# An adaLN block with attention and routed experts: which weight pages are cast to bf16 in DRAM, and which come as casting loads

## What was changed

One more page is cast from DRAM to DRAM at the start, behind wo's loads, so that all five late pages are; the six "pc" items of expert 7, and the wait for v_macc in front of the later conversions, are gone. The twelve "w7" items, one behind each routed tile from the second on, are now casting loads that GpSimd issues straight from the f32 weights, half a page each, where SyncE loaded halves of the bf16 pages. They wait for the last shared tile alone (p_dn at 2 * NT) and no longer for one more tile each.

```diff
-    s += [("n1", i) for i in range(4, 8)] + [("lwo", h) for h in range(8)] + [("pc", n) for n in range(4)]
+    s += [("n1", i) for i in range(4, 8)] + [("lwo", h) for h in range(8)] + [("pc", n) for n in range(5)]
...
     f = with_weights(f, loads((12, 13, 14, 15), LOW) + loads((20, 21), LOW))
-    f += [("pc", n) for n in range(4, 11)]
     f += [("ldx", 0), ("ldx", 1)] + with_weights(post_run(range(0, 3)), loads((22, 23), LOW) + loads((6, 14), UPP))
...
-    d_w16 = nc.dram_tensor("w_bf16", [11, 128, 4 * HE], BF16, kind="Internal")
+    d_w16 = nc.dram_tensor("w_bf16", [5, 128, 4 * HE], BF16, kind="Internal")
...
                 def load_late(n):
                     if n == 0:
-                        sync.wait_ge(d_pre, 11 * 16)
+                        sync.wait_ge(d_pre, 5 * 16)
                         sync.wait_ge(p_map, 4)
...
-                def load_last(n):
-
-                    sync.wait_ge(p_dn, 2 * (NT + n))
-                    cols = slice(2 * HE * (n % 2), 2 * HE * (n % 2 + 1))
-                    sync.dma_start(out=w_region(n // 2)[:, cols], in_=d_w16[5 + n // 2][:, cols]).then_inc(d_w7, 16)
...
-                def pieces(e, q):
+                def pieces(e, q, part):
 
                     if q < 4:
                         src = (dwsg, dwsu)[q // 2] if e == E else (dwgate, dwup)[q // 2][e]
-                        return src.rearrange("(h p k) n -> h p k n", h=2, k=4)[q % 2]
-                    return dwdown[e].rearrange("(c p) n -> p c n", p=128)[:, 2 * (q % 2):2 * (q % 2) + 2, :]
+                        return src.rearrange("(h p k) n -> h p k n", h=2, k=4)[q % 2][:, part, :]
+                    cs = slice(part.start // 2, part.stop // 2)
+                    return dwdown[e].rearrange("(c p) n -> p c n", p=128)[:, 2 * (q % 2):2 * (q % 2) + 2, :][:, cs, :]
 
-                def fetch(region, e, q):
+                def fetch(region, e, q, part=slice(0, 4)):
 
-                    view = "p (k n) -> p k n"
-                    dst = w_region(region).rearrange(view, k=4 if q < 4 else 2)
-                    gpsimd.dma_start(out=dst, in_=pieces(e, q)).then_inc(d_ws if e == E else d_wm[q // 2], 16)
+                    cols = slice(HE * part.start, HE * part.stop)
+                    dst = w_region(region)[:, cols].rearrange("p (k n) -> p k n", n=HE if q < 4 else 2 * HE)
+                    done = d_ws if e == E else d_w7 if e == 7 else d_wm[q // 2]
+                    gpsimd.dma_start(out=dst, in_=pieces(e, q, part)).then_inc(done, 16)
+
+                def weights_last(n):
+
+                    gpsimd.wait_ge(p_dn, 2 * NT)
+                    fetch(n // 2, 7, n // 2, slice(2 * (n % 2), 2 * (n % 2) + 2))
 
                 def convert(n):
 
-                    if n == 4:
-                        gpsimd.wait_ge(v_macc, 44)
-                    e, q = held(UPP + PLACE.get(LATE[n], LATE[n])) if n < 5 else (7, n - 5)
+                    e, q = held(UPP + PLACE.get(LATE[n], LATE[n]))
                     dst = d_w16[n].rearrange("p (k n) -> p k n", k=4 if q < 4 else 2)
-                    gpsimd.dma_start(out=dst, in_=pieces(e, q)).then_inc(d_pre, 16)
+                    gpsimd.dma_start(out=dst, in_=pieces(e, q, slice(0, 4))).then_inc(d_pre, 16)
...
+                    elif kind == "w7":
+                        weights_last(n)
```

More of the change, by code:

```diff
@@ L720, in _ @@
                         load_late(n)
-                    elif kind == "w7":
-                        load_last(n)
                 for dch in range(2):
```

## What the kernel has to compute

```python
def _L0_attn_ref(x, wq, wk_down, wv_down, wk_up, wv_up, wo):
    q = (x @ wq).reshape(Bq, Tq, N_KV, N_REP, HEAD_DIM)      # 8 heads of 128, 2 KV heads
    k = jnp.einsum('bkhl,ld->bkhd', (x @ wk_down).reshape(...), wk_up)
    v = jnp.einsum('bkhl,ld->bkhd', (x @ wv_down).reshape(...), wv_up)
    ...                                                      # causal softmax attention
    return y @ wo

def _L0_ffn_ref(x, W_g, W_gate, W_up, W_down, W_shared_gate, W_shared_up, W_shared_down):
    shared = jax.nn.silu(xf @ W_shared_gate) * (xf @ W_shared_up) @ W_shared_down
    topk_scores, topk_idx = jax.lax.top_k(jax.nn.softmax(xf @ W_g, axis=-1), 2)
    ...                                                      # combine: the scores by token and expert
    gate = jax.nn.silu(jnp.einsum('nd,edh->enh', xf, W_gate))   # 8 experts, 1024 x 512
    up = jnp.einsum('nd,edh->enh', xf, W_up)
    y = jnp.einsum('enh,ehd->end', gate * up, W_down)
    return (shared + jnp.einsum('end,ne->nd', y, combine)).reshape(B, T, D)

# layer 0 (adaln); sa, ca, ga, sb, cb, gb are the six parts of silu(c) @ wmod
h = _layernorm(x, axis=-1) * (1 + ca) + sa
x = x + ga * _L0_attn_ref(h, ...)
h = _layernorm(x, axis=-1) * (1 + cb) + sb
x = x + gb * _L0_ffn_ref(h, ...)
```

## The kernel as it stood

| | |
|---|---|
| runs | 740.05, 780.61, 737.72 us; median 740.05 |
| profiled execution | 737.25 us; its span 735.5 us on the slowest core (725.3 to 735.5) |
| busy | PE 580.3 (79%), DVE 389.0 (53%), ACT 316.9 (43%), POOL 258.7 (35%) |
| HBM | read 134.24 MB, written 45.09 MB |
| chain that ended last | PE 54%, DMA 19%, issue 9%, DVE 8%, ACT 7% |

### Profiler output for the unedited kernel

How to read it: one execution, slowest core, us unless ns; L and a number is a source line. 1 busy time by engine, 2 the same in 40 slices (tenths; PEclk the granted TensorE clock), 3 DMA queues, 4 the chain that set the end, 5 groups by cost and what they waited for, 6 DMA issues and landing times.

```text
span 735.5 us, 14676 instructions; the slowest of 8 cores (725.3 to 735.5 us)
## 1 busy us (share of the span) xinstructions
PE 580.3 (79%) x4115; PEld 278.0 (38%) x4115; DVE 389.0 (53%) x604; ACT 316.9 (43%) x427; POOL 258.7 (35%) x250
## 2 busy tenths in 40 slices
PE   0449586787887675777749999899999999899991
PEld 0445232232221221222325555445554455445550
DVE  7567687774455765777564566523333333333331
ACT  0161264666867374767314433233333333233330
POOL 3021523240200101212210025126666766676664
PEclk9998797896998797889888999999999999999997
DMA  8999999999999999869997886789998878788876
GB/s 211 237 297 334 228 210 198 208 236 231 225 191 116 173 209 263 243 178 275 213 195 195 238 211 205 201 286 154 171 167 142 133 127 130 128 132 133 135 119 86
DMA packets 53175, 142.80 MB, mean 194 GB/s; under 512 B 7184, under 2 KB 7664, under 8 KB 53040
## 3 DMA queue, kind: packets, MB, share of 16 engines
q0 software_dynamic: 26304, 62.42, 56.2%
q1 hardware_dynamic: 25488, 79.18, 34.0%
q10 hardware_dynamic: 1312, 0.28, 0.2%
HBM read 134.24 MB, written 45.09 MB: 244 GB/s over the span
## 4 chain that ended last, share of the span: by engine, by line
PE 54%; DMA 19%; issue 9%; DVE 8%; ACT 7%; POOL 1%; ACTq 1%; DVEq 0%; POOLq 0%; SPq 0%
PE sp L1169 16%; PE ps L1169 8%; PE sp L1165 6%; DMA wq_in<-wq 5%; DMA y<-yb,idx_s 4%; DMA h_rows<-h2o 4%; PE sp L1059 4%; ACT pT L1801 3%; PE ps L993 3%; PE ps L1165 3%; PE ps L1158 3%; PE ps L1083 3%; DMA wsd_in<-w_sd 2%; DMA xg<-h_rows,idx_g 2%; DVE acc L1319 2%
## 5 line engine op out<-in xcount | busy, mean ns | idle before, releaser
L1801 ACT ACTIVATE pT<-sp 128x1024 bf16<-128x1024 f32 (+3 forms) x160 | 134.2, 894 | 80.0 <-PE sp L1066 39.1
L1169 PE MATMUL sp<-w_q,xT 128*128 x624 | 148.6, 381 | 5.6 <-issue 3.9
L863 POOL DMA_INDIRECT y<-yb,idx_s x78 | 122.1, 1565 | 72.2 <-DMA y<-yb,idx_s 43.8
L1623 DVE TENSOR_TENSOR act_s<-sp,silu_s 128x512 bf16<-128x512 f32 x55 | 38.0, 692 | 154.7 <-PE sp L1169 130.4
L1848 ACT ACTIVATE silu_s<-sp 128x512 bf16<-128x512 f32 x55 | 32.8, 597 | 140.1 <-PE sp L1169 103.0
L1834 ACT COPY xT<-ps 128x1024 bf16<-128x1024 bf16 x55 | 55.5, 1010 | 84.6 <-PE ps L1158 84.6
L1169 PEld LDWEIGHTS sp<-w_q,xT 128*128 128x128 bf16 x624 | 59.5, 98 | 73.6 <-issue 20.6
L1059 PE MATMUL sp<-q_aug,k_aug 64*128 64x512 bf16 (+3 forms) x320 | 57.5, 398 | 23.2 <-ACT pT L1801 22.0
L1169 PE MATMUL ps<-w_q,actT 128*128 x312 | 73.7, 379 | 1.1 <-ACT actT L1840 1.1
L1642 DVE SCALAR_TENSOR_TENSOR yb<-ps,w_slot,gbv 128x512 f32<-128x512 f32 x78 | 58.6, 751 | 27.2 <-PE ps L1169 18.7
L1165 PE MATMUL sp<-w_q,xT 128*128 128x512 bf16 x256 | 62.1, 387 | 4.3 <-ACT xT L1834 4.1
(11 more groups left out here) (224 smaller groups left out, 791.6 us busy)
## 6 DMA issues: line engine op xcount, KB each, us to landing
wm<-wmod SPq DMA_DIRECT2D x48, 512.0 KB, 17.5
xr<-x SPq DMA_DIRECT2D x16, 512.0 KB, 23.9
xw<-x SPq DMA_DIRECT2D x16, 512.0 KB, 10.7
y<-xw SPq DMA_DIRECT2D x16, 512.0 KB, 8.9
w_q<-w_up POOLq DMA_DIRECT2D x14, 512.0 KB, 31.3
w_q<-w_gate POOLq DMA_DIRECT2D x14, 512.0 KB, 12.9
yb<-y SPq DMA_DIRECT2D x12, 512.0 KB, 6.8
y<-yb SPq DMA_DIRECT2D x12, 512.0 KB, 6.9
```

Source lines behind the costliest of these rows:

```text
L863: gpsimd.indirect_dma_start(dy_half[:, :], bass.IndirectOffsetOnAxis(ap=idx_s[:, dch, r:r + 1], axis=0), yb[:, r % 3, cols], None, compute ...
L1169: m = pe.matmul(dst, lhsT, w_q[k // 4][:, bass.ds(o, HE)], start=start, stop=stop)
L1623: vec.tensor_tensor(act_s[:], ps[1][:, :], silu_s[:], ALU.mult).then_inc(v_act, 1)
L1801: act.activation(pT[:, u % 4, :, 0:w], sp[u % 2][:, :, 0:w], ACT.Exp).then_inc(a_exp, 1)
```

## Measured

Run time stayed within half a per cent, down by 0.38%.

| | before | after |
|---|---|---|
| median of 17 runs | 740.58 us | 736.69 us |
| ratio, 95% interval | | 0.9962 [0.9945, 0.9980] |
| profiled execution, span of its slowest core | 737.25, 735.5 us | 740.3, 738.7 us |
| HBM read, written | 134.24, 45.09 MB | 131.09, 41.94 MB |
| first gather, mean of the cores | 465.9 us | 457.2 us |

A forecast was written before the change was run, and what follows sets the result against it. The prediction took the 16 DMA engines to be full from about 195 us on, in the last attention stage. It summed 740 - 9 + 2 + 2 = 735, then 733 us for a disturbed run, 8 in 10 between 719 and 746 us.

The forecast's parts named there:

- The casting loads would cost TensorE 2 us: Routed tiles: twelve casting loads in the scatters' queue would cost TensorE 2 us, buffers and quiet tiles absorbing most lag.
- The 13 us of lag: First routed tiles: scatter 5.3 us plus load 1.7 us against a 5.9 us tile, over twelve tiles, may build up 13 us.
- What the casts replace: Routed tiles: each casting load replaces a bf16 load that lands in 4.3 us on another queue; no saving was counted.
- A cast load takes 1.7 us of the engines: Routed tiles: by the software queue's rate of 6.6 us a MB, each casting load takes 1.7 us of the engines.
- 9 us won up to the routed tiles, less 2 us lost early: Last attention stage, from 195 us: 9 us won by less DMA traffic; 2 us lost at 80 to 130 us.
- the two transfers named: Chain of waits after 195 us: h2 store of 13.72 us and wsd_in load of 18.21 us, perhaps falling to 6 to 9.
- The last step of the sum: Whole kernel: from 735 to 733 us, since a disturbed run lifts the median before by about 1 us.
- The strongest other side, 752 us,: Casts delay scatters and gathers, all 13 us of lag reaches TensorE, attention returns only 3 us: 752 us; no separate chance given.

## Looking back

### Why the prediction was wrong

The main cause of the measured outcome: taking expert 7's six DRAM-to-DRAM conversions out, with the shift in the order of the list that came with it, makes the kernel 1.4% faster (with that alone, and plain bf16 loads as before, 729.4 against 740.8 us, ratio 0.986), and the casting loads that GpSimd issues in their place take 1.0% back (with them alone 747.2 against 740.8 us, ratio 1.010). What is left is 0.4%.

- **The casting loads would cost TensorE 2 us. This step failed.** They cost 7: the 39 routed tiles took 241.7 us from first to last add into y instead of 234.9, and the kernel with the casts alone was 1.0% slower, 5.7 us of it in the routed tiles. The prediction had the mechanism, more DMA work a tile than the tile has time for, and worked out a lag of 13 us, but let three yb buffers and the 26 tiles without loads absorb it. They did not: with no loads for expert 7 at all the stage took 229.3 us, so the casting loads cost 12.4 us against nothing, nearly that whole lag. All of it falls in the first 14 tiles (96.8 us against 83.5 without loads); the later ones took 144.9 against 145.8 us, and gave nothing back, since TensorE has no slack in them (600 to 670 us in the changed kernel it was busy for 67.8 to 70.0 of the 70 us, by core). Nor was the yb buffer where the lag arrived: TensorE waited for the gathered rows, 5.1 us from 482 to 580 us in the mean of the cores, where it had been 0.3.
- **The 13 us of lag are right in part by luck.** They were worked out from 5.3 us, the time in which one add lands, plus 1.7 us of engine time; what fills the engines is the work of a tile, one gather and two adds, estimated at 4.94 us, plus the load's 1.8 to 2.0. The two sums happen to be nearly the same.
- **What the casts replace.** The plain bf16 loads were counted as free, being on another queue. Without them the kernel took 723.2 us, with them 729.4: they cost 5.9 us of the stage. The net of 7 us is so small only because the loads before were dear too. Why they are, the runs do not show: by their engine time (5.7 to 6.0 us a tile with the load, against 5.9 of TensorE) they should cost 1 us or so.
- **A cast load takes 1.7 us of the engines.** This was about right: 1.8 us by the sum over the routed stage, 2.0 by one 70 us window, against 0.8 and 1.05 for a bf16 load of the same landed bytes. The bytes read decide, not the queue: GpSimd loading bf16 gave the time back (729.9 us), and a cast from bf16 to float16 left it so, at 0.97 us a load.
- **9 us won up to the routed tiles, less 2 us lost early.** The first gather came 8.7 us earlier, so the size was right, and the two transfers named did leave the chain of waits: a store of the second normalisation's rows (h2) of 13.7 us and a load of the shared expert's down weights (wsd_in) of 18.2 us. The 2 us lost early, from one more page converted at the start, are not seen: the last of the first normalisation's statistics reach GpSimd at 143.7 us before and 143.8 after.
- **The cause of those 9 us was only half seen.** The prediction put all of it to traffic. With the traffic gone and the order of the list kept, the ratio was 0.9986 [0.9960, 1.0012]; with the order changed and the traffic kept, 1.0025 [1.0001, 1.0048]; only both together gave 0.986 on one chip, and 0.992 on another, there with the twelve loads issued by GpSimd as casts from bf16 to float16. The order starts the second normalisation's first tile some 6 us earlier, and with full DMA engines the wait for the shared expert's down weights (wsd_in) swallows that. So the right size of this term is luck in part.
- **The last step of the sum.** 740 - 9 + 2 + 2 is 735, and the prediction took 2 us more off for a disturbed run that it took to lift the median by 1 us. The median of 17 runs is 740.6 us, so there was nothing to take off.
- **The strongest other side, 752 us,** did not come: it had the casts' full 13 us right, but put them against free loads, and the attention stage at 3 us.

What stays open is how much of the gain goes through TensorE's clock. The granted clock from 195 to 355 us was 0.863 before, 0.894 with the traffic alone gone, 0.870 with the order alone changed and 0.941 with both; in the changed kernel with one page put back in its late place, two cores with 0.93 and 0.91 had their first gather at 454.6 and 455.9 us, the other six with 0.88 or 0.89 at 460.1 to 465.6. Whether the clock made the stage short, or the absence of stalls the clock high, no run separates. Open too are the exact sizes on different chips. The kernel before took 740.8 us on one chip and 735.2 and 735.6 on two others, while kernels with traffic and order both gone took 729.4 to 729.9 on the first two: the gain of this half is 1.4% on one and 0.8% on the other. The change as a whole was measured only beside a kernel before at 740.6 us, and no chip ran both causes together beside each alone.

### What to carry to other kernels

Charge a casting load to the DMA engines by the bytes that it reads, and compare the sum of a tile's DMA work with the tile's time on the bounding engine; once the sum is above it, count the whole lag (an estimated 10 to 12 us here, 12.4 measured), since no quiet stretch gives it back if the bounding engine has no slack. "On another queue" is not free: leave the transfer out once and see (5.9 us here). And where a schedule spreads work by counting list entries, taking an entry out is a second change; put an empty one in its place before the gain is credited to the work removed.

### What the runs showed of the hardware

- With the same 256 KB landed, a load from f32 took an estimated 1.8 to 2.0 us of all 16 DMA engines, one from bf16 0.8 to 1.05 us, and a cast with equal bytes on both sides 0.9 to 0.97 us. Whether SyncE or GpSimd issued the bf16 loads made 0.7 us of difference in 235 us.
- Two accumulating adds of 256 KB each from f32 rows, and a gather of 128 rows of bf16, take an estimated 4.94 us of all 16 engines, so that 12 such tiles fill 85% of 70 us while moving 9.1 MB, 130 GB/s.
- Behind seven DRAM-to-DRAM conversions the DMA share was 1.06 while 124 GB/s moved (215 to 235 us of the kernel before); with them gone the same 20 us had a share of 0.43 at 85 GB/s, and with one of them back 0.33 at 58 GB/s.
- Cores of one execution can differ in the granted clock of a stage and with it in its length, as in one kernel here: first gather at 454.6 and 455.9 us on two cores with 0.93 and 0.91, at 460.1 to 465.6 us on six with 0.88 or 0.89.
